# One ring of three PSUM banks for the score maxima and the transposes of the second attention

## The chip, the cores and the metric

One core of one Trainium2 chip runs the kernel. The metric is the device time of one launch in microseconds (us); the median of three runs stands for a kernel. TensorE (PE), VectorE (DVE), ScalarE (ACT) and GpSimd (POOL) run side by side and wait for each other through semaphores. PSUM has eight banks of 128 partitions x 512 fp32 values, and all results of TensorE land there.

## The reference, cut to what matters

```python
# a first attention (16 heads, S = 1024, B = 2), then a block with a second, causal attention and a mixture of experts
h = _rmsnorm(x, ln1_w)
qkv = jnp.einsum('bsh,oh->bso', h, wqkv)          # 16 query heads, 4 key and 4 value heads, 8 wide
q, k = _apply_rope(q, cos, sin), _apply_rope(k, cos, sin)
scores = jnp.einsum('bqhd,bkhd->bhqk', q, k) * scale
scores = jnp.where(causal[None, None], scores, jnp.finfo(scores.dtype).min)
probs = jax.nn.softmax(scores, axis=-1)
attn = jnp.einsum('bhqk,bkhd->bqhd', probs, v)
x = x + jnp.einsum('bso,ho->bsh', attn, wo)
h = _rmsnorm(x, ln2_w)                             # then gate, top 2 of 8 experts, and their sum
```

## The kernel before

The change is in the second attention. Its stage runs over `HEADS` = 8 heads J (one per batch and query head of a group; the four groups are done together), and each head over `FSTEPS` = 12 steps, one for each 128 keys by half of the queries. All engines follow the same order, written out by hand.

In a step TensorE issues, in this order:

- a pair of score matmuls into one of two `SC` slots (line 1541), which `exps` on ScalarE reads (line 672);
- the first half of the step's maxima pieces (`max_pieces`, line 1340, with a mask matmul on line 1343 where several groups share a piece);
- the second pair of score matmuls, and the second half of the pieces;
- the step's event, if `BESIDE` names one: a transpose or a small product, called a turn here (`beside`);
- in odd steps, two `weigh2` calls (probabilities times values into `PV`, line 1515).

A maxima piece computes scores for the **next** head with the queries along the partitions, so that VectorE can take each row's maximum over up to 512 columns (`reduce_pieces`, lines 921 and 925). The maxima are needed before the next head's scores. A head has 38 pieces. `SHARE` = (4, 3, 2, 2, 4, 4, 4, 4, 4, 3, 2, 2) puts them beside the steps of heads 1 to 6. Head 0 has 65 (`FIRST`), since it also finishes its own second half of the queries, and head 7 has none.

Pieces alternate between the two banks of `MX`. Piece n waits until VectorE has reduced piece n - 2:

```python
if n >= 2:
    pe.wait_ge(s["m2red"], n - 1)
o = MX[:, n % 2, 0:groups * w]
```

Every turn uses the one bank `XP`. Before a turn, `taken(*in_xp)` waits until the turn before it has been read. The turns are `qa` and `qb` (queries without and with their maxima; read by ScalarE, lines 547 and 551), `out` (the attention's output, turned back at line 1522; ScalarE first copies `PV` out in `sums2_out`, line 659, and VectorE reads the turn in `divide`, line 940), `kt`, `aot`, `wo2`, `h4`, `router`, `norm3`, `qkv` and, in head 0, `out_b` and `turn`. In heads 1 to 6 `qb` stands in step 0, `qa` in step 2, `out` of the head before in step 3, `qb` of the next head in step 4, `out` in step 6 and `qa` in step 8. `aot`, `wo2` and `h4` add turns to steps 5, 7, 9 and 10 of heads 4 and 5.

Of the kernel before, what the change touches and what calls it, by code (L numbers as in the profile page):

```python
# [114 lines left out]
def maxima_beside(J, step):  # L115

    if J == 0:
        own = sum(FIRST[:4])
        first = sum(FIRST[:step])
        return pieces(0, EARLY + first, EARLY + first + FIRST[step]) if step < 4 else pieces(1, first - own, first - own + FIRST[step])  # L120
    first = sum(SHARE[:step])
    return pieces(J + 1, first, first + SHARE[step]) if J + 1 < HEADS else []


def build(nc, a_x, Wq, bq, Wk, bk, Wv, bv, Wo, bo, ln1, ln2, wqkv, wo, gate, w13, w2, cin, wmod, rope, out):
    with ExitStack() as ctx:
# [316 lines left out]
        def _(act):  # L443
# [58 lines left out]
            def turned3(part):  # L502
                act.wait_ge(s["h3T"], part + 1)
                act.activation(HT2[:, :], XP[:, :], ACT.Copy, scale=lns[:, 0:1]).then_inc(s["h3c"], 1)
# [113 lines left out]
            def beside(kind, n, c):  # L618
                if kind == "qa":
                    q_turned(n, c, XP[:, :])  # L620
                if kind == "qb":
                    q_with_max(n, c, XP[:, :])
                if kind == "norm3":
                    turned3(n)
                if kind == "kt":
                    act.wait_ge(s["kz1"], 4)
                    act.wait_ge(s["kT"], 2 * n + c + 1)
                    keys_turned(n, c, XP[:, :])
                if kind == "aot":
                    act.wait_ge(s["aoT"], 2 * n + c + 1)  # L630
                    act.activation(AOT[:, c * CH:(c + 1) * CH], XP[:, :], ACT.Copy).then_inc(s["aoTc"], 1)
                if kind == "h4":
                    act.wait_ge(s["h4T"], 2 * n + c + 1)
                    act.activation(HT[n][:, c * CH:(c + 1) * CH], XP[:, :], ACT.Copy, scale=lns[:, 1:2]).then_inc(s["h4Tc"], 1)
# [87 lines left out]
        def _(dve):  # L722
# [73 lines left out]
            def out_b(part):  # L796

                dve.wait_ge(s["opb"], part + 1)
                dve.wait_ge(s["fa"], part + 1)
                dve.scalar_tensor_tensor(out=FT[:, :], in0=XP[:, :], scalar=modc[:, 2, part // 2:part // 2 + 1],  # L800
                                         in1=FT[:, :], op0=ALU.mult, op1=ALU.add).then_inc(s["fb"], 1)

            def residual(part):
                dve.wait_ge(s["opT"], part + 1)
                o = X[:, part // 2, half_of(part), :]
                tt(o, tiles(XP[:, :]), o, ALU.add).then_inc(s["x1"], 1)
# [5 lines left out]
            def rotate(n):  # L812

                b, t = n // 4, 2 * (n % 4)
                half = HD // 2
                dve.wait_ge(s["qkv"], n + 1)
                if n >= 2:
                    dve.wait_ge(s["qk"], n - 1)
                src = XP[:, 0:2 * QKV].rearrange("p (t n) -> p t n", t=2)
# [93 lines left out]
            def reduce_pieces(some):  # L913
                for n, t, g, groups, masked, k0, w in some:
# [4 lines left out]
                    src = MX[:, n % 2, 0:groups * w]  # L919
# [103 lines left out]
            def beside(kind, n, c):  # L1023
# [9 lines left out]
                if kind == "kt":  # L1033
                    dve.wait_ge(s["kz1"], 4)
                    dve.wait_ge(s["kT"], 2 * n + c + 1)
                    keys_turned(n, c, XP[:, :])
                if kind == "wo2":
                    own = half_of(c)
                    dve.wait_ge(s["wo2"], 2 * n + c + 1)
                    tt(H2[n][:, own, :], tiles(XP[:, :]), H2[n][:, own, :], ALU.add).then_inc(s["h2b"], 1)  # L1040
                if kind == "router":
                    dve.wait_ge(s["lg"], n + 1)
                    dve.tensor_copy(L8[:, :, :], XP[:, 0:NT * E].rearrange("p (t e) -> p t e", e=E)).then_inc(s["lgx"], 1)
# [101 lines left out]
        def _(pe):  # L1145
# [29 lines left out]
            def out_part(part, first):  # L1175

                pe.wait_ge(s["norm"], part * PAIRS + first + 4)
                for p in range(first, first + 4):
                    ins = mm(XP[:, :], wos[:, p, :], AT[:, part % 2, p, :], start=(p == first), stop=(p == first + 3))  # L1179
                ins.then_inc(s["opb" if first else "opa"], 1)  # L1180

            def turn_out_part(part):
                pe.wait_ge(s["fb"], part + 1)
                turn_rows(XP, FT[:, :].rearrange("p (t d) -> p t d", d=128)).then_inc(s["opT"], 1)

            def turn_norm3(part):
                pe.wait_ge(s["hn"], part + 1)
                turn_rows(XP, XN[:, 1, :, :]).then_inc(s["h3T"], 1)

            def qkv(n):  # L1190
                pe.wait_ge(s["h3c"], n // 2 + 1)
                for i in range(2):
                    t = 2 * (n % 2) + i
                    ins = mm(XP[:, i * QKV:(i + 1) * QKV], HT2[:, t * 128:(t + 1) * 128], WQKVT[:, 0:QKV], start=True, stop=True)
# [131 lines left out]

            def max_pieces(some):
                for n, t, g, groups, masked, k0, w in some:
# [108 lines left out]
            def beside(kind, n, c):  # L1437
                if kind == "out_b":
# [7 lines left out]
                if kind == "qa":  # L1446
                    turn_q(n, c, XP)
                if kind == "qb":
                    turn_q_with_max(n, c, XP)
                if kind == "out":  # L1450
                    turn_out(n, c)
                if kind == "kt":
                    pe.wait_ge(s["ks"], n + 1)
                    turn_keys(n, c, XP)
                if kind == "aot":
                    pe.wait_ge(s["ao"], (n + 1) * 2 * HPG)
                    turn_rows(XP, AO[n][:, half_of(c), :]).then_inc(s["aoT"], 1)
                if kind == "wo2":
                    pe.wait_ge(s["aoTc"], 2 * n + c + 1)
                    for t in range(HALF):  # L1460
                        i = c * HALF + t
                        ins = mm(XP[:, t * 128:(t + 1) * 128], AOT[:, i * 128:(i + 1) * 128], WOT[:, :], start=True, stop=True)
                    ins.then_inc(s["wo2"], 1)
                if kind == "h4":
                    pe.wait_ge(s["hn"], 4 + 2 * n + c + 1)
                    turn_rows(XP, XN[:, c, :, :]).then_inc(s["h4T"], 1)
                if kind == "router":
                    pe.wait_ge(s["h4Tc"], 2 * n + 2)
                    for t in range(NT):
                        ins = mm(XP[:, t * E:(t + 1) * E], HT[n][:, t * 128:(t + 1) * 128], gates[:, :], start=True, stop=True)  # L1470
                    ins.then_inc(s["lg"], 1)

            def taken(kind, n, c):

                if kind == "out_a":
                    pe.wait_ge(s["fa"], n + 1)
                if kind == "out_b":
                    pe.wait_ge(s["fb"], n + 1)
                if kind == "turn":
                    pe.wait_ge(s["x1"], n + 1)  # L1480
                if kind == "norm3":
                    pe.wait_ge(s["h3c"], n + 1)
                if kind == "qkv":
                    pe.wait_ge(s["rope"], n + 1)
                if kind == "qa":
                    pe.wait_ge(s["qta"], 2 * n + c + 1)
                if kind == "qb":
                    pe.wait_ge(s["qtb"], 2 * n + c + 1)
                if kind == "out":
                    pe.wait_ge(s["ao"], 2 * n + c + 1)  # L1490
                if kind == "kt":
                    pe.wait_ge(s["kTa"], 2 * n + c + 1)
                    pe.wait_ge(s["kTd"], 2 * n + c + 1)
                if kind == "aot":
                    pe.wait_ge(s["aoTc"], 2 * n + c + 1)
                if kind == "wo2":
                    pe.wait_ge(s["h2b"], 2 * n + c + 1)
                if kind == "h4":
                    pe.wait_ge(s["h4Tc"], 2 * n + c + 1)
                if kind == "router":  # L1500
                    pe.wait_ge(s["lgx"], n + 1)
# [17 lines left out]
            def turn_out(J, c):  # L1519
                pe.wait_ge(s["ov"], J * 2 + c + 1)  # L1520
                for t in range(4):
                    ins = pe.transpose(XP[:, t * 128:(t + 1) * 128], OV[:, t * 128:(t + 1) * 128], ident)
                ins.then_inc(s["ovt"], 1)

            in_xp = ("out_a", 3, 0)
            for J in range(HEADS):
                b = J // HPG
                for step in range(FSTEPS):
# [29 lines left out]
            taken(*in_xp)  # L1558
# [85 lines left out]
```

## Time and profile before

| | |
|---|---|
| median of 3 runs | 1267.98 us (1266.4 to 1269.69) |
| profiled execution | 1267.21 us, its span 1265.5 us |
| TensorE busy | 1186.7 us (94%) |
| VectorE, ScalarE, GpSimd busy | 777.5, 602.5, 623.4 us |
| mean granted TensorE clock | 0.975 |

The first attention fills the span up to about 743 us. The second attention's steps follow, to 1076.8 us, and then the experts. In the trace a row of PE is one or more merged matmuls and a row of PEld merged weight loads. A bracket behind a row gives the idle time before it and what ended that. Matmuls overlap in the pipeline, so the busy share of PE counts many of its short waits as busy; the weight load of a matmul that waits for a semaphore shows the moment of release.

### The profile page before, as it was taken

Reading aid. Unit: us, or ns where it says so; the run is one execution under the profiler, and the core shown is the slowest. Engines: PE = TensorE matmul, PEld = TensorE weight load, DVE = VectorE, ACT = ScalarE, POOL = GpSimd, SP = SyncE. Lnnn points to the kernel's source line nnn. Section 1 sums busy time; section 2 is a strip of 40 time slices with the busy share of each in tenths; the row PEclk is TensorE's granted clock in tenths of the full one; section 3 lists DMA queues with packets and bytes.
Section 4 is the critical chain, followed back from the end, with each engine's and each line's share of the span. In section 5 each row is a group of like instructions: output and inputs, shape, how many; then the busy total and the mean of one; then the engine's idle time right before and its main releaser. Section 6 shows DMA issues by size and latency. Waiting matters only on the chain.

```text
span 1265.5 us, 17968 instructions
## 1 busy us (share of the span) xinstructions
PE 1186.7 (94%) x6664; PEld 639.3 (51%) x6664; DVE 777.5 (61%) x1372; ACT 602.5 (48%) x874; POOL 623.4 (49%) x457
## 2 busy tenths in 40 slices
PE   5899999999999999999999778899999998999897
PEld 3454444445544454454545344555555553665564
DVE  6666666656665576565666356767777670455455
ACT  2245655444654456544456514466666556432121
POOL 1388887768986789887789800221122112000000
PEclk9699999999999999999999879999999999999999
DMA  6000000000000000000000000000000000000000
GB/s 190 1 2 1 2 1 2 1 1 1 1 1 1 2 1 1 1 2 1 2 1 2 1 0 1 1 1 1 1 2 1 2 1 1 1 1 7 10 2 17
DMA packets 9334, 8.33 MB, mean 7 GB/s; under 512 B 3104, under 2 KB 8736, under 8 KB 8992
## 3 DMA queue, kind: packets, MB, share of 16 engines
q1 hardware_dynamic: 9248, 7.19, 1.9%
q8 instruction: 53, 0.87, 0.3%
q14 instruction: 33, 0.27, 0.1%
HBM read 6.01 MB, written 1.05 MB: 6 GB/s over the span
## 4 chain that ended last, share of the span: by engine, by line
PE 83%; DVE 6%; issue 4%; POOL 3%; ACT 2%; DMA 0%; SPq 0%; ACTq 0%; POOLq 0%; DVEq 0%
PE SC L1289 18%; PE PV L1300 17%; PE MX L1263 6%; PE PV L1515 6%; PE MX L1340 6%; PE SC L1541 5%; PE SC L1571 4%; PE SC L1572 4%; PE MX L1582 4%; POOL TS L404 3%; PE XP L1246 2%; PE XP L1307 2%; PE XP L1179 2%; DVE M L925 2%; DVE MC L845 2%
## 5 line engine op out<-in xcount | busy, mean ns | idle before, releaser
L404 POOL TENSOR_TENSOR TS<-TS,P 128x1024 f32<-128x1024 f32 x192 | 457.2, 2381 | 82.9 <-ACT P L514 61.5
L845 DVE TENSOR_REDUCE MC<-MX 128x2 f32<-128x1024 f32 x246 | 301.4, 1225 | 166.6 <-PE MX L1263 162.5
L514 ACT ACTIVATE P<-SC 128x1024 f32<-128x1024 f32 x256 | 249.1, 1023 | 201.5 <-PE SC L1289 199.6
L1300 PE MATMUL PV<-P,V 128*64 128x512 f32 x1024 | 246.4, 602 | 0.0
L1289 PE MATMUL SC<-QHL,KK 64*128 64x512 f32 x1024 | 165.3, 401 | 0.0
L925 DVE TENSOR_REDUCE M<-MX 128x1 f32<-128x512 f32 (+2 forms) x176 | 114.9, 687 | 63.9 <-PE MX L1343 31.2
L418 POOL TENSOR_SCALAR_AFFINE_SELECT P<-P 128x256 f32<-128x256 f32 x64 | 26.1, 408 | 228.6 <-ACT P L672 228.6
L1300 PEld LDWEIGHTS PV<-P,V 128*64 128x64 f32 x1024 | 64.9, 136 | 118.2 <-issue 91.5
L672 ACT ACTIVATE P<-SC 128x1024 f32<-128x1024 f32 (+1 forms) x96 | 88.2, 953 | 74.3 <-PE SC L1541 74.3
L1263 PE MATMUL MX<-KK,QHL 64*128 64x512 f32 x492 | 112.6, 453 | 4.4 <-DVE MC L845 3.5
L1289 PEld LDWEIGHTS SC<-QHL,KK 64*128 64x128 f32 x1024 | 94.2, 186 | 42.6 <-issue 24.8
L401 POOL TENSOR_TENSOR TS<-P 128x1024 f32<-128x1024 f32 x32 | 75.8, 2368 | 67.9 <-ACT P L514 67.9
L1289 PE MATMUL SC<-QHL,KL 64*128 64x512 f32 x512 | 101.3, 392 | 0.0
L1289 PE MATMUL SC<-MWB,OM 64*128 64x512 f32 x512 | 101.0, 390 | 0.0
L1263 PEld LDWEIGHTS MX<-KK,QHL 64*128 64x128 f32 x492 | 46.8, 186 | 102.8 <-DVE MC L845 56.0
L707 ACT ACTIVATE P<-SC 128x512 f32<-128x512 f32 x64 | 38.2, 598 | 126.8 <-PE SC L1572 126.6
L921 DVE CUSTOM_DVE_ANT_0 TS<-MX,tri 128x384 f32<-128x384 f32 (+1 forms) x128 | 76.2, 622 | 32.7 <-PE MX L1340 31.1
L727 DVE TENSOR_TENSOR P<-P,SC 128x512 f32<-128x512 f32 x64 | 43.9, 687 | 78.2 <-ACT P L707 78.0
L672 ACT ACTIVATE AT<-SC 128x512 f32<-128x512 f32 (+2 forms) x96 | 61.1, 670 | 51.9 <-PE SC L1541 51.3
L1340 PE MATMUL MX<-QHL,QTA 128*128 128x512 f32 (+3 forms) x192 | 67.6, 407 | 15.3 <-DVE M L925 9.6
L1582 PEld LDWEIGHTS MX<-W2T,P 128*128 128x128 f32 x512 | 61.3, 192 | 20.2 <-DVE P L727 16.8
L1571 PE MATMUL SC<-AT,W13T 128*128 128x512 f32 x128 | 66.7, 603 | 3.3 <-DVE P L727 3.3
(230 smaller groups left out, 1517.5 us busy)
## 6 DMA issues: line engine op xcount, KB each, us to landing
W13T<-in_L_ffn_w SPq DMA_DIRECT2D x1, 2048.0 KB, 8.0
X<-in_L_attn_x SPq DMA_DIRECT2D x2, 512.0 KB, 5.6
W2T<-in_L_ffn_w SPq DMA_DIRECT2D x1, 1024.0 KB, 9.8
MWB<-MR SPq DMA_DIRECT2D x64, 2.0 KB
out<-TS SPq DMA_DIRECT2D x4, 256.0 KB, 2.3
wqs<-in_L_attn_Wq SPq DMA_DIRECT2D x1, 512.0 KB, 4.2
wos<-in_L_attn_Wo SPq DMA_DIRECT2D x1, 512.0 KB, 5.4
AT<-in_L_wmod SPq DMA_DIRECT2D x1, 384.0 KB, 4.5
```

The lines of the kernel that those rows point to most:

```text
L404: pool.tensor_tensor(TS[:, U % 2, :], TS[:, U % 2, :], buf1(kt), ALU.add).then_inc(s["sum"], 1)
L514: act.activation(buf1(kt), SCW[:, kt % 2, :], ACT.Exp, scale=DK ** -0.5).then_inc(s["exp"], 1)
L672: act.activation(PX[step % 4][:, 2 * hh:2 * hh + 2, off:CH], SC[:, n % 2, :, off:CH], ACT.Exp, scale=HD ** -0.5).then_inc(s["exp2"], 1)
L845: dve.tensor_reduce(MC[:, i % 2, :, i // 2], place(T, i), AX_X, ALU.max).then_inc(s["mred"], 1)
L921: ins = dve.tensor_tensor_reduce(out=junk[:, n % 2, 0:w], in0=src, in1=tri[:, CH - w:CH].bitcast(F32), scale=1.0, scalar=-3.0e38, op0=ALU. ...
L925: ins = dve.tensor_reduce(M2[:, t, g:g + groups, k], src.rearrange("p (g q) -> p g q", g=groups), AX_X, ALU.max)
L1263: ins = mm(o[:, h, :], QH[T % QBUFS][own, t * 128:(t + 1) * 128], KK[b][own, kc * CH:(kc + 1) * CH], start=True, stop=True)
L1289: ins = mm(SC[:, kt % 2, h, :], k, q[own, :], start=(term == 0), stop=(term == 3))
L1300: ins = mm(PV[64 * h:64 * h + 64, :], V1[b][:, kt, :], buf1(kt)[:, h * CH:(h + 1) * CH], start=(kt == 0), stop=(kt == NT - 1))
L1340: ins = mm(o[:, k, :], QTA[:, t * 128:(t + 1) * 128], KT[J // HPG][g + k][:, k0:k0 + w], start=k == 0, stop=groups == 1)
L1571: mm(SC[:, t % 2, 0, :], W13T[:, e, f * 128:(f + 1) * 128], HT[b][:, c * CH:(c + 1) * CH], start=True, stop=True)
L1582: ins = mm(MX[:, c, t * 128:(t + 1) * 128], G[:, c, f, t * 128:(t + 1) * 128], W2T[:, e, f * D:(f + 1) * D], start=(f == 0), stop=(f == 1))
```

## The change

Both banks of `MX` and the bank `XP` form one ring. `ring()` walks through the heads and steps in TensorE's order, first the pieces of a step and then its turns, and gives use k the bank k % 3. Whoever writes or reads a piece or a turn asks `bank(use)`. Before each use TensorE calls `claim(use)`, which waits until the last use of that same bank, three uses ago, has been read, be it a piece (`m2red`) or a turn (`taken`). `divide` on VectorE gets one more wait, for the end of the `divide` before. Matmuls, their sizes and their order stay, as do the orders of the other engines.

```diff
+def ring():
+    where, k = {}, 0
+    for J in range(HEADS):
+        for step in range(FSTEPS):
+            for use in [piece[0] for piece in maxima_beside(J, step)] + BESIDE.get((J, step), []):
+                where[use] = k % 3
+                k += 1
+    return where
...
+        def bank(use):
+            i = WHERE.get(use, 2 if isinstance(use, tuple) else use % 2)
+            return XP[:, :] if i == 2 else MX[:, i, :]
...
             def divide(J, c):
                 dve.wait_ge(s["ovt"], J * 2 + c + 1)
-                x4 = XP[:, :].rearrange("p (t g r) -> p t g r", t=4, g=NG)
+                if J * 2 + c:
+                    dve.wait_ge(s["ao"], J * 2 + c)
+                x4 = bank(("out", J, c)).rearrange("p (t g r) -> p t g r", t=4, g=NG)
...
+            held = [None, None, ("out_a", 3, 0)]
+            def claim(use):
+                i = WHERE[use]
+                if isinstance(held[i], tuple):
+                    taken(*held[i])
+                elif held[i] is not None:
+                    pe.wait_ge(s["m2red"], held[i] + 1)
+                held[i] = use
...
-                    if n >= 2:
+                    if n >= EARLY:
+                        claim(n)
+                    elif n >= 2:
                         pe.wait_ge(s["m2red"], n - 1)
-                    o = MX[:, n % 2, 0:groups * w].rearrange("p (g q) -> p g q", g=groups)
+                    o = bank(n)[:, 0:groups * w].rearrange("p (g q) -> p g q", g=groups)
...
                     for event in BESIDE.get((J, step), []):
-                        taken(*in_xp)
+                        claim(event)
                         beside(*event)
-                        in_xp = event
...
-            taken(*in_xp)
+            for use in held:
+                taken(*use)
```

All other lines of the diff put `bank(...)` in the place of `XP` or `MX` in the functions named above.

## Rows read from the trace of the kernel before

**Rows 1.** The page, the chain of work that ended last, by engine.

```profile
PE 83%; DVE 6%; issue 4%; POOL 3%; ACT 2%; DMA 0%; SPq 0%; ACTq 0%; POOLq 0%; DVEq 0%
```

**Rows 2.** Waits, 740 to 1080 us: total us, times, longest.

```profile
PEld MX L1340 <- DVE M L925: 43.5, 91, 2.3
...
PEld MX L1340 <- DVE M L921: 12.6, 36, 0.8
...
PE MX L1340 <- DVE M L925: 10.0, 20, 2.0
```

**Rows 3.** Windows of heads 0, 3 and 7: PE, PEld, DVE, ACT, POOL busy, clock.

```profile
743.00:811.50 68.50, 54.56 (x264) 30.11 (x262) 47.97 (x124) 23.83 (x33) 8.67 (x20) 0.96 0.00 1
...
889.00:926.40 37.40, 35.70 (x227) 21.04 (x223) 27.20 (x73) 21.59 (x30) 6.49 (x16) 1.00 0.00 1
...
1044.70:1076.80 32.10, 25.91 (x181) 12.90 (x178) 1.10 (x4) 20.87 (x29) 6.48 (x16) 0.95 0.00 1
```

**Rows 4.** Waits, 889 to 926.4 us, one head.

```profile
PEld MX L1340 <- DVE M L925: 4.4, 11, 0.5
...
PEld MX L1340 <- DVE M L921: 1.2, 4, 0.5
```

**Rows 5.** Timeline of the weight loads: start, us, what, [idle before, releaser].

```profile
901.85 0.19 PEld L1340 LDWEIGHTS MX<-KL,QTA 128*128 128x128 f32 x1 [0.53 <-DVE M L925]
902.44 0.19 PEld L1340 LDWEIGHTS MX<-KL,QTA 128*128 128x128 f32 x1 [0.41 <-DVE M L925]
...
905.90 0.19 PEld L1340 LDWEIGHTS MX<-KL,QTA 128*128 128x128 f32 x1 [0.41 <-DVE M L925]
...
913.29 0.19 PEld L1340 LDWEIGHTS MX<-KK,QTA 128*128 128x128 f32 x1 [0.41 <-DVE M L925]
...
917.58 0.19 PEld L1340 LDWEIGHTS MX<-KK,QTA 128*128 128x128 f32 x1 [0.29 <-DVE M L921]
919.88 0.19 PEld L1340 LDWEIGHTS MX<-KL,QTA 128*128 128x128 f32 x1 [0.49 <-DVE M L925]
...
929.17 0.19 PEld L1340 LDWEIGHTS MX<-KK,QTA 128*128 128x128 f32 x1 [0.18 <-DVE M L925]
```

**Rows 6.** Timeline of the matmuls in the same head.

```profile
902.78 0.60 PE L1313 MATMUL XP<-ident,QSJ 128*128 128x128 f32 x4
...
906.33 0.86 PE L1515 MATMUL PV<-AT,V 128*32 128x256 f32 x16
...
910.59 0.63 PE L1522 MATMUL XP<-ident,OE 128*128 128x128 f32 x4 [0.63 <-ACT OE L659]
...
913.67 1.92 PE L1515 MATMUL PV<-P,V 128*32 128x512 f32 x16
...
917.92 0.60 PE L1313 MATMUL XP<-ident,QSJ 128*128 128x128 f32 x4
```

**Rows 7.** Timeline of VectorE in the same head.

```profile
901.10 2.57 DVE L925 TENSOR_REDUCE M<-MX 128x1 f32<-128x512 f32 x4 [1.95 <-PE MX L1340]
904.56 2.57 DVE L925 TENSOR_REDUCE M<-MX 128x4 f32<-128x512 f32 x4 [0.88 <-PE MX L1343]
...
911.95 1.97 DVE L925 TENSOR_REDUCE M<-MX 128x1 f32<-128x512 f32 x3
```

**Rows 8.** Timeline of ScalarE: the copy of the sums, and of a turn.

```profile
909.85 0.59 ACT L659 ACTIVATE OE<-PV 128x512 f32<-128x512 f32 x1
...
930.08 0.60 ACT L551 ACTIVATE MWB<-XP 128x512 fp32r<-128x512 f32 x1 [0.43 <-PE XP L1313]
```

**Rows 9.** Timeline of head 0, VectorE and the matmuls.

```profile
748.33 1.97 DVE L925 TENSOR_REDUCE M<-MX 128x4 f32<-128x512 f32 x3 [0.45 <-PE MX L1343]
...
749.42 3.59 PE L1179 MATMUL XP<-AT,wos 128*128 128x512 f32 x8
...
808.57 3.00 PE L1515 MATMUL PV<-P,V 128*32 128x512 f32 x16
```

**Rows 10.** Window behind head 0's last pieces: matmul busy, clock, DMA.

```profile
808.50:811.50 3.00, 3.00 (x18) 0.56 0.00 0
```

More of the change, by code:

```diff
@@ L503, in turned3 @@
                 act.wait_ge(s["h3T"], part + 1)
-                act.activation(HT2[:, :], XP[:, :], ACT.Copy, scale=lns[:, 0:1]).then_inc(s["h3c"], 1)
+                act.activation(HT2[:, :], bank(("norm3", part, 0)), ACT.Copy, scale=lns[:, 0:1]).then_inc(s["h3c"], 1)
             def exps(U, kt):
@@ L799, in out_b @@
                 dve.wait_ge(s["fa"], part + 1)
-                dve.scalar_tensor_tensor(out=FT[:, :], in0=XP[:, :], scalar=modc[:, 2, part // 2:part // 2 + 1],
+                dve.scalar_tensor_tensor(out=FT[:, :], in0=bank(("out_b", part, 0)), scalar=modc[:, 2, part // 2:part // 2 + 1],
                                          in1=FT[:, :], op0=ALU.mult, op1=ALU.add).then_inc(s["fb"], 1)
@@ L805, in residual @@
                 o = X[:, part // 2, half_of(part), :]
-                tt(o, tiles(XP[:, :]), o, ALU.add).then_inc(s["x1"], 1)
+                tt(o, tiles(bank(("turn", part, 0))), o, ALU.add).then_inc(s["x1"], 1)
             def residual_stats(part):
@@ L818, in rotate @@
                     dve.wait_ge(s["qk"], n - 1)
-                src = XP[:, 0:2 * QKV].rearrange("p (t n) -> p t n", t=2)
+                src = bank(("qkv", n, 0))[:, 0:2 * QKV].rearrange("p (t n) -> p t n", t=2)
                 q4 = src[:, :, 0:NQK].rearrange("p t (h d) -> p t h d", d=HD)
@@ L918, in reduce_pieces @@
                     k = 0 if masked else 1
-                    src = MX[:, n % 2, 0:groups * w]
+                    src = bank(n)[:, 0:groups * w]
                     if masked and groups == 1:
@@ L1035, in beside @@
                     dve.wait_ge(s["kT"], 2 * n + c + 1)
-                    keys_turned(n, c, XP[:, :])
+                    keys_turned(n, c, bank((kind, n, c)))
                 if kind == "wo2":
@@ L1177, in out_part @@
                 pe.wait_ge(s["norm"], part * PAIRS + first + 4)
+                o = bank(("out_b", part, 0)) if first else XP[:, :]
                 for p in range(first, first + 4):
-                    ins = mm(XP[:, :], wos[:, p, :], AT[:, part % 2, p, :], start=(p == first), stop=(p == first + 3))
+                    ins = mm(o, wos[:, p, :], AT[:, part % 2, p, :], start=(p == first), stop=(p == first + 3))
                 ins.then_inc(s["opb" if first else "opa"], 1)
@@ L1183, in turn_out_part @@
                 pe.wait_ge(s["fb"], part + 1)
-                turn_rows(XP, FT[:, :].rearrange("p (t d) -> p t d", d=128)).then_inc(s["opT"], 1)
+                turn_rows(bank(("turn", part, 0)), FT[:, :].rearrange("p (t d) -> p t d", d=128)).then_inc(s["opT"], 1)
             def turn_norm3(part):
                 pe.wait_ge(s["hn"], part + 1)
-                turn_rows(XP, XN[:, 1, :, :]).then_inc(s["h3T"], 1)
+                turn_rows(bank(("norm3", part, 0)), XN[:, 1, :, :]).then_inc(s["h3T"], 1)
             def qkv(n):
@@ L1193, in qkv @@
                     t = 2 * (n % 2) + i
-                    ins = mm(XP[:, i * QKV:(i + 1) * QKV], HT2[:, t * 128:(t + 1) * 128], WQKVT[:, 0:QKV], start=True, stop=True)
+                    ins = mm(bank(("qkv", n, 0))[:, i * QKV:(i + 1) * QKV], HT2[:, t * 128:(t + 1) * 128], WQKVT[:, 0:QKV], start=True, stop=True)
                 ins.then_inc(s["qkv"], 1)
@@ L1325, in turn_q_with_max, with taken @@
                 turn_stack(o, QSJ[:, :, :, :].bitcast(F32), c).then_inc(s["tb"], 1)
+            def taken(kind, n, c):
+                if kind == "out_a":
+                    pe.wait_ge(s["fa"], n + 1)
+                if kind == "out_b":
+                    pe.wait_ge(s["fb"], n + 1)
+                if kind == "turn":
+                    pe.wait_ge(s["x1"], n + 1)
+                if kind == "norm3":
+                    pe.wait_ge(s["h3c"], n + 1)
+                if kind == "qkv":
+                    pe.wait_ge(s["rope"], n + 1)
+                if kind == "qa":
+                    pe.wait_ge(s["qta"], 2 * n + c + 1)
+                if kind == "qb":
+                    pe.wait_ge(s["qtb"], 2 * n + c + 1)
+                if kind == "out":
+                    pe.wait_ge(s["ao"], 2 * n + c + 1)
+                if kind == "kt":
+                    pe.wait_ge(s["kTa"], 2 * n + c + 1)
+                    pe.wait_ge(s["kTd"], 2 * n + c + 1)
+                if kind == "aot":
+                    pe.wait_ge(s["aoTc"], 2 * n + c + 1)
+                if kind == "wo2":
+                    pe.wait_ge(s["h2b"], 2 * n + c + 1)
+                if kind == "h4":
+                    pe.wait_ge(s["h4Tc"], 2 * n + c + 1)
+                if kind == "router":
+                    pe.wait_ge(s["lgx"], n + 1)
+            held = [None, None, ("out_a", 3, 0)]
[6 more added lines that the diff above has]
+                held[i] = use
             def max_pieces(some):
@@ L1437, in beside @@
             def beside(kind, n, c):
+                o = bank((kind, n, c))
                 if kind == "out_b":
@@ L1469, in beside @@
                     for t in range(NT):
-                        ins = mm(XP[:, t * E:(t + 1) * E], HT[n][:, t * 128:(t + 1) * 128], gates[:, :], start=True, stop=True)
+                        ins = mm(o[:, t * E:(t + 1) * E], HT[n][:, t * 128:(t + 1) * 128], gates[:, :], start=True, stop=True)
                     ins.then_inc(s["lg"], 1)
[L1473 to L1501, printed above, removed]
             def weigh2(J, pvi):
@@ L1519, in turn_out @@
             def turn_out(J, c):
+                o = bank(("out", J, c))
                 pe.wait_ge(s["ov"], J * 2 + c + 1)
                 for t in range(4):
-                    ins = pe.transpose(XP[:, t * 128:(t + 1) * 128], OV[:, t * 128:(t + 1) * 128], ident)
+                    ins = pe.transpose(o[:, t * 128:(t + 1) * 128], OV[:, t * 128:(t + 1) * 128], ident)
                 ins.then_inc(s["ovt"], 1)
-            in_xp = ("out_a", 3, 0)
             for J in range(HEADS):
```

27 lines of the change are left out of this document (14 added, 13 removed).

## The prediction

> **What bounds the kernel now.** I read the page's chain of work first. TensorE carries 83% of it [rows 1], so a change pays where TensorE waits. Then I read the waits of the second attention, the only stage that the change touches. The largest of TensorE there are those for VectorE's maxima: 43.5, 12.6 and 10.0 us, some 147 waits [rows 2]. The reader is to see that piece n stands still until VectorE has reduced piece n - 2. The windows then say whether VectorE is itself the bound. In a usual head it is busy 27.2 of 37.4 us [rows 3], so it isn't on the average: it is late only in bursts, four pieces at a time, and idles between them. In head 0 it is busy 48.0 of 68.5 us, and for long stretches without a gap. Head 7 has no pieces (VectorE is busy 1.1 us). Last I read the timelines of one head, step by step.
>
> These waits aren't worth their sum. One head shows 4.4 + 1.2 us of them [rows 4], but that is idle time of the weight loads, and part of it lies under matmuls that still stream. I count instead by how far the next fixed work (a score pair, a weighing) moves.
>
> **The change part by part.** *The pieces.* Call the pieces of a step p1 to p4 and their reductions r1 to r4. In step 4, VectorE begins r1 at 901.10, and its four take 2.57 us [rows 7]. p3 is loaded at 901.85, just behind r1; p4 at 902.44, just behind r2; the turn follows at 902.78 [rows 5, 6]. So the reductions release one piece each 0.59 us, and a piece holds TensorE for 0.34 us after its release (902.78 - 902.44).
>
> With three banks p3 waits for no reduction of its own step. p4 waits for r1 and goes where p3 was. What comes next depends on the step:
>
> - *A turn follows (steps 0, 4 and 8).* The turn takes the bank of p2 and waits for r2. It starts where p4 did. Gain: 902.78 - 902.44 = 0.34 us in step 4, 917.92 - 917.58 = 0.34 in step 8, and in step 0, from the load at 929.17, some 0.3 (its turn follows as closely). Together 1.0 us.
> - *No turn (steps 5 and 7).* The weighing comes straight behind p4, at 906.33 and 913.67 behind the loads at 905.90 and 913.29 [rows 5, 6]. p4 is now released one reduction earlier: 0.6 us each, 1.2 together. Step 5 can keep step 4's 0.34 as well: its own r1 starts when p1 is there (904.56, after 0.88 us of idleness [rows 7]), so it moves along.
> - *Step 6.* Its turn `out` waits for ScalarE's copy of the sums (909.85, 0.59 us), and starts at 910.59 after an idle 0.63 us [rows 6, 8]. A bank more can't help here: gain 0. What was won before stays, since that copy follows the step's own exponentials, which follow its scores.
> - *Steps with two or three pieces (9, 10, 11, 1, 2, 3).* The turn of step 8 has taken the third bank, so in step 9 the second piece waits for r4 of step 8, and only the wait of the third piece (load at 919.88, 0.49 us idle [rows 5]) partly goes. I take 0.25 us for all six, between 0 and the 0.49 that this one load shows, twice (1.0).
>
> That makes 1.0 + 1.2 + 0.25 = 2.45 us a head, and 14.7 for heads 1 to 6. In heads 4 and 5, steps 5 and 7 hold a turn too, so each gains 0.34 and not 0.6: minus 4 x 0.26 = 1.0.
>
> *Head 0.* Here VectorE is often the bound, and only what starts it earlier counts. In step 0, `out_b` begins at 749.42, behind p7 [rows 9]. In the ring it needs the bank of p5. r5 is the first of the three reductions at 748.33, each 0.66 us, and the 0.45 us of idleness before it goes, since p5 no longer waits for r3. Its end comes at 748.33 + 0.66 - 0.45 = 748.54, so the turn gains 0.8 us, and VectorE waits for exactly this turn. In the last step five pieces and no turn stand before the weighing at 808.57: 0.6. Between them I count three of the steps with a turn at 0.34, where VectorE has a gap to fill: 1.0. Together 2.4 us, with 0.8 and 4.5 as bounds (the first turn alone; all twelve steps at 0.34 with the 0.45 on top).
>
> *The waits that are new.* A piece may now wait for a turn's reader. Where VectorE reads the turn (`out`, `qkv`, `wo2`, `out_b`, `turn`, `router`), that reading stands ahead of the next step's r1 in its queue, and it was r1 that the third piece waited for before. So it costs nothing. Where ScalarE reads it, the copy starts when the turn has landed (the turn itself ended the idle time before the copy at 930.08) and takes 0.60 [rows 8], while the third piece comes behind a score pair and two pieces. From the turn at 902.78 (0.60 us, then the copy) it is over at 904.0, in new times 903.7. The third piece of step 5 comes after 904.5, for r1 begins at 904.56 less 0.34 and p2 and a score pair follow. Cover: 0.8 us. In step 1 it is thinner, some 0.3 us, as the pieces are shorter. If it were gone, a piece would stand for at most one copy, 0.60 us, and behind it the scores, the weighing and then the exponentials. I take 0. The extra wait of `divide` asks for work that ended several steps ago: 0, with 0.1 us x 15 as its upper end if the extra wait took as long as one of the smallest gaps, off the chain in any case.
>
> *Head 7, the first attention and the experts:* 0; their banks and waits are the same, but for looser waits between head 7's turns, which wait for ScalarE anyway.
>
> Sum: 14.7 - 1.0 + 2.4 = 16.1 us. The profiled execution took 1267.21 us (span 1265.5), 0.8 under the median of the runs, so the forecast is 1267.98 - 16.1 = 1251.9, rounded to **1252 us**.
>
> *The clock.* Behind head 0's last pieces TensorE ran with a mean granted clock of 0.56, so mostly at its lower level of 1.2 GHz, and the weighing took 3.00 us [rows 9, 10] where one of the same shape took 1.92 at full clock [rows 6]. Before it TensorE had stood for VectorE. Fewer stands could save that 1.1 us, and a shifted schedule could lose as much at another place. I take 0, plus or minus 3.
>
> The Trainium skill ("TensorE: Matmul & The Clock Gate", "A second HAM failure mode: psum-queue depth-cycling") tells of a kernel that cycled through PSUM banks, and whose many short idle times kept the clock falling. By that rule a kernel that cycles through three banks would run slower than one where TensorE stands less often. The trace doesn't bear it out for the usual head: the granted clock is 1.00 in it, with all its short waits [rows 3].
>
> **The rivals.**
>
> *More than forecast.* If p4 found r1 done too, the usual head would lose nearly its whole wait. At most that is the 5.6 us of [rows 4]; less the part under streaming matmuls I put it at 4.5. That gives 6 x 4.5 + 2.4 = 29 us, so 1239. Against it: r1 begins only when p1 is there, and lasts 0.64 us, about as long as p2, the score pair and p3 stream.
>
> *The gain is given back.* Each step's scores also wait for the exponentials two slots ago, and `out` for ScalarE's copy. If these set the pace, only their own delays count: in the chain TensorE would wait for ScalarE where it waited for VectorE, and the time would stay at 1265 to 1270. For it: the idle 0.63 us before `out`. Against it: ScalarE is busy 21.6 of 37.4 us [rows 3], and its work starts when the scores arrive. The Trainium skill (same page, "HAM oscillation — how this bites in real kernels") reports a kernel to which PSUM double-buffering gave no further gain. By that rule the time is the old one, 1268; there the waits were for DMA, and in this trace they are for the very reads that free a bank.
>
> *Slower: a ring that waits for ScalarE.* Three turns a head are read by ScalarE with a third piece close behind (`qb`, `qb`, `qa`). If ScalarE came to them late, behind two exponentials, pieces would stand, VectorE would idle, and the head would grow. To eat 2.45 us, each of the three must hold its piece 0.8 us beyond its cover, so come 1.1 to 1.6 us late. At 1.5 us beyond cover the time would be 1267.98 - 16.1 + 18 x 1.5 = 1279. Against it: the copy at 930.08 follows its turn at once [rows 8].
>
> *That the change doesn't do what it says* is excluded: the third piece of a step had only `m2red` to wait for, and that wait goes.
>
> **How the numbers follow.** The forecast has 0.70, with its own range of 1244 to 1260 (head gain 1.5 to 3.5 us, head 0 0.8 to 4.5, the clock 3). More than forecast: 0.12. Given back: 0.12. Slower: 0.06. A measurement of this kernel can tell about 0.3%, 3.8 us, from no change. So faster is 0.70 + 0.12 = 0.82, the same 0.12, slower 0.06. The range reaches from near the first rival to 1262, short of the other two (0.18 left out).
>
> **What would show it.** The usual head falls from 37.4 to about 35.0 us. The third piece of a four-piece step has no wait behind a reduction, and the fourth a single one. The waits for the maxima fall from 66 us to about half. Waits of line 1340 for ScalarE's copies stay near zero. VectorE's idle time in a usual head falls from 10.2 to about 7.8 us. Head 7 keeps its 32.1 us. The prediction is wrong if the turns of step 4 and 8 don't move up to the place of p4's load, if step 6's `out` gives the gain back, or if the clock of the usual head leaves 1.00.

## The result and the profile after

| | before | after |
|---|---|---|
| median | 1267.67 us (1266.4 to 1269.69, 4 runs) | 1246.34 us (1244.45 to 1248.21, 4 runs) |
| ratio, 95% interval | | 0.9827 [0.9809, 0.9846] |
| span of the profiled execution | 1265.5 us | 1243.1 us |

The change saves 21.3 us, 1.7%; 16.1 were forecast, and the forecast of 1252 us is 5.7 us too high. Each ratio, here and below, is taken against runs of the kernel before on the same occasion. In the lines of the changed kernel a piece is line 1405, a score pair 1577, a reduction 944 or 940, a weighing 1551.

TensorE still carries the chain of work that ended last, as in [rows 1]:

```profile
PE 84%; DVE 6%; issue 4%; ACT 2%; POOL 2%; DMA 0%; SPq 0%; ACTq 0%; DVEq 0%; POOLq 0%
```

The waits of the second attention, 740 to 1052 us (total us, times, longest), answer to [rows 2]. First the weight loads, then the matmuls:

```profile
PEld MX L1405 <- DVE M L944: 10.1, 28, 1.4
...
PEld MX L1559 <- DVE M L944: 7.0, 5, 1.4
PEld XP L1405 <- DVE M L944: 3.6, 12, 0.5
...
PEld XP L1405 <- DVE M L940: 3.3, 10, 0.9
...
PEld MX L1405 <- DVE M L940: 2.3, 10, 0.3
...
PE MX L1559 <- ACT OE L678: 7.2, 9, 2.1
PE MX L1559 <- DVE M L944: 3.3, 3, 1.1
...
PE MX L1405 <- DVE M L944: 1.7, 3, 1.2
```

The pieces waited 66 us in the three rows before; in these they wait 10.1 + 3.6 + 3.3 + 2.3 + 1.7 = 21.0 (21.7 with the smallest rows of that kind, where the same view before has 67.2). Part has moved to the turns, which waited for no reduction before: `out` (line 1559) has 10.3 us in the two rows shown, and all turns together 27.4. So the waits for the maxima of pieces and turns fell from 67.2 to 49.1 us. No row has a piece waiting for ScalarE's copy of a turn.

Head 3 by itself, loads of weights, answers to [rows 5]. The first two rows are p4 and the turn of step 4, the third is p4 of step 5:

```profile
891.57 0.19 PEld L1405 LDWEIGHTS XP<-KL,QTA 128*128 128x128 f32 x1 [0.29 <-DVE M L944]
...
892.17 0.42 PEld L1335 LDWEIGHTS MX<-ident,QSJ 128*128 128x128 f32 x4 [0.41 <-DVE M L944]
...
894.76 0.19 PEld L1405 LDWEIGHTS MX<-KL,QTA 128*128 128x128 f32 x1 [0.30 <-DVE M L944]
```

VectorE in the same steps (answers to [rows 7]):

```profile
890.83 0.69 DVE L944 TENSOR_REDUCE M<-XP 128x1 f32<-128x512 f32 x1 [1.94 <-PE XP L1405]
891.44 1.28 DVE L944 TENSOR_REDUCE M<-MX 128x1 f32<-128x512 f32 x2
892.63 0.68 DVE L944 TENSOR_REDUCE M<-XP 128x1 f32<-128x512 f32 x1
894.01 0.69 DVE L944 TENSOR_REDUCE M<-MX 128x4 f32<-128x512 f32 x1 [0.70 <-PE MX L1408]
```

The reader is to see that r1 begins at 890.83, p4 is released at 891.57 behind r1 (before, p3 was), and the turn at 892.17 behind r2, where p4 stood. VectorE's four reductions of step 4 still take about 2.5 us, but its gap between steps 4 and 5 shrinks from 0.88 to 0.70 us. The windows of heads 0, 3 and 7 (length, busy us of PE, PEld, DVE, ACT and POOL, clock, DMA) answer to [rows 3]:

```profile
746.00:807.00 61.00, 52.51 (x261) 29.41 (x260) 45.61 (x124) 22.70 (x30) 8.62 (x20) 0.97 0.00 1
879.20:913.70 34.50, 32.96 (x226) 20.75 (x222) 26.31 (x72) 21.64 (x30) 6.45 (x16) 1.00 0.00 1
1023.80:1052.00 28.20, 22.81 (x160) 11.41 (x160) 1.10 (x4) 19.49 (x27) 6.46 (x16) 1.00 0.01 1
```

The next table is worked out from the start of the first score matmul of each head in the traces (head 7 up to its last score matmul). It holds the experiments as well.

| us | head 0 | 1 | 2 | 3 | 4 | 5 | 6 | 7 |
|---|---|---|---|---|---|---|---|---|
| before | 67.2 | 39.6 | 37.9 | 37.4 | 39.5 | 41.7 | 37.0 | 28.1 |
| after | 61.2 | 36.8 | 35.3 | 34.6 | 37.8 | 38.0 | 34.3 | 26.5 |
| after, once more | 63.1 | 37.3 | 35.3 | 34.6 | 37.8 | 38.0 | 34.3 | 28.0 |
| ring, old wait kept | 70.6 | 40.0 | 38.3 | 37.9 | 40.1 | 40.5 | 37.6 | 26.6 |
| ring in head 0 alone | 61.3 | 39.3 | 37.8 | 37.4 | 39.5 | 40.0 | 37.1 | 26.5 |
| ring in heads 1 to 7 alone | 69.7 | 36.7 | 35.4 | 34.6 | 37.8 | 38.0 | 34.3 | 26.5 |
| short reductions, before | 55.5 | 35.3 | 33.9 | 33.3 | 35.7 | 35.9 | 33.1 | 26.5 |
| short reductions, ring | 49.1 | 35.1 | 33.7 | 33.1 | 35.4 | 35.7 | 32.9 | 26.5 |
| late copies, before | 68.3 | 45.9 | 43.5 | 42.2 | 43.8 | 46.8 | 42.1 | 30.1 |
| late copies, ring | 64.5 | 44.9 | 43.2 | 40.9 | 43.7 | 46.1 | 40.3 | 32.4 |

And the steps of head 3, between the first score matmuls of neighbouring steps (us):

| step | 0 | 1 | 2 | 3 | 4 | 5 | 6 | 7 | 8 | 9 | 10 | 11 |
|---|---|---|---|---|---|---|---|---|---|---|---|---|
| before | 3.42 | 2.59 | 1.39 | 3.72 | 3.04 | 3.98 | 3.85 | 4.55 | 2.75 | 3.90 | 1.19 | 3.02 |
| after | 3.20 | 2.35 | 1.40 | 3.71 | 2.76 | 3.39 | 3.86 | 3.95 | 2.46 | 3.55 | 1.19 | 2.78 |
| late copies, before | 3.43 | 3.60 | 1.63 | 7.23 | 3.07 | 3.99 | 3.86 | 4.55 | 2.74 | 3.89 | 1.19 | 3.01 |
| late copies, ring | 3.22 | 4.05 | 1.40 | 5.67 | 2.76 | 4.35 | 3.86 | 3.95 | 2.47 | 5.18 | 1.19 | 2.78 |
| `out` in step 7, ring | 3.21 | 2.34 | 1.40 | 3.71 | 2.76 | 3.39 | 2.20 | 5.59 | 2.46 | 3.54 | 1.19 | 2.79 |

### The profile page after: what moved, and what is told of

It is laid out like the page before. It is cut to its first block, busy times and chain, and to the rows that moved or that the text cites. A ratio compares the mean times of both kernels' runs of the same rounds, so it can differ in the third digit from the quotient of the medians.

```text
span 1243.1 us, 17983 instructions
## 1 busy us (share of the span) xinstructions
PE 1170.2 (94%) x6664; PEld 638.8 (51%) x6664; DVE 769.7 (62%) x1372; ACT 602.4 (48%) x874; POOL 622.5 (50%) x457
## 4 chain that ended last, share of the span: by engine, by line
PE 84%; DVE 6%; issue 4%; ACT 2%; POOL 2%; DMA 0%; SPq 0%; ACTq 0%; DVEq 0%; POOLq 0%
PE SC L1311 19%; PE PV L1322 18%; PE MX L1285 6%; PE PV L1551 5%; PE SC L1577 5%; PE SC L1607 4%; PE SC L1608 4%; PE MX L1618 4%; PE MX L1405 3%; PE XP L1329 3%; PE XP L1268 3%; PE XP L1201 2%; DVE M L944 2%; POOL TS L423 2%; DVE MC L864 2%
## 5 line engine op out<-in xcount | busy, mean ns | idle before, releaser
L944 DVE TENSOR_REDUCE M<-MX 128x1 f32<-128x512 f32 (+2 forms) x119 | 77.9, 683 | 41.8 <-PE MX L1408 21.1
L746 DVE TENSOR_TENSOR P<-P,SC 128x512 f32<-128x512 f32 x64 | 43.8, 686 | 78.3 <-ACT P L726 78.1
L1618 PEld LDWEIGHTS MX<-W2T,P 128*128 128x128 f32 x512 | 61.3, 192 | 20.3 <-DVE P L746 16.8
L1607 PE MATMUL SC<-AT,W13T 128*128 128x512 f32 x128 | 66.6, 602 | 3.3 <-DVE P L746 3.3
L1608 PE MATMUL SC<-AT,W13T 128*128 128x512 f32 x128 | 66.2, 599 | 0.0
L1618 PE MATMUL MX<-W2T,P 128*128 128x128 f32 x512 | 62.5, 275 | 2.8 <-DVE P L746 2.8
```

Source lines behind the costliest of these rows:

```text
L944: ins = dve.tensor_reduce(M2[:, t, g:g + groups, k], src.rearrange("p (g q) -> p g q", g=groups), AX_X, ALU.max)
L1607: mm(SC[:, t % 2, 0, :], W13T[:, e, f * 128:(f + 1) * 128], HT[b][:, c * CH:(c + 1) * CH], start=True, stop=True)
L1608: mm(SC[:, t % 2, 1, :], W13T[:, e, FFN + f * 128:FFN + (f + 1) * 128], HT[b][:, c * CH:(c + 1) * CH], start=True, stop=True).then_inc(s[" ...
L1618: ins = mm(MX[:, c, t * 128:(t + 1) * 128], G[:, c, f, t * 128:(t + 1) * 128], W2T[:, e, f * D:(f + 1) * D], start=(f == 0), stop=(f == 1))
```

## The experiments

**1. Is it the wait or the banks?** The ring's banks, with the old wait put back.

```diff
                     if n >= EARLY:
                         claim(n)
-                    elif n >= 2:
+                    if n >= 2:
                         pe.wait_ge(s["m2red"], n - 1)
```

> The three banks are used in turn as in the changed kernel, but each piece still waits for the reduction two pieces before it as well. My theory (the gain is the reduction that the third bank spares a piece): the time is that of the kernel before, 1267.7 us, within 3 us. A rival, that the gain comes from the turns, which no longer share one bank, or from the clock: 1255 us or less.

Measured: 1270.4 us, ratio 1.0033 [1.0021, 1.0045]. The whole gain is gone, so it was the wait of the pieces, neither the banks nor the turns. The time is within the 3 us allowed, but 3.2 us above the runs of the kernel before beside it, and clear of them: heads 1 to 4 and 6 are 0.4 to 0.6 us longer than before (head 3: 37.9 for 37.4), 0.06 us in each step whose pieces wait for reductions. The banks' order and a second wait for each piece are what differs there; the second wait is the likely cause, but wasn't tried alone.

**2 and 3. Which heads gain?** The ring in a part of the heads; the other heads alternate between the banks of `MX`, with turns in `XP`, as before.

```diff
-                where[use] = k % 3
+                where[use] = k % 3 if J == 0 else 2 if isinstance(use, tuple) else use % 2
```

(In the second kernel the condition is `J > 0`. In both, the last uses of the banks are waited for at the end of the stage, pieces too.)

> The ring in head 0 alone; heads 1 to 7 use the banks as before. The prediction said 2.4 us for head 0: 1265.3 us. The two traces show head 0 at 67.2 us before and 61.2 after, 6.0 us, of which some 1.1 to 1.7 us may be a stretch at the lower clock that went away. If the trace is right: 1261.7 to 1263.4 us.

> The ring in heads 1 to 7 alone; head 0 uses the banks as before. The prediction said 13.7 us: 1254 us. The traces show 16.4 us for heads 1 to 6 and 1.6 for head 7, with two stretches at the lower clock gone that are worth 1.7 us at most each: 1250 to 1253 us. If the two parts add up, this gain and that of the ring in head 0 alone make 21.3 us, within 3.

Measured: head 0 alone 1259.59 us, 0.9949 [0.9936, 0.9961], 7.6 us less. Heads 1 to 7 alone 1251.1 us, 0.9873 [0.9859, 0.9887], 16.1 us less, as expected; head 0 alone is 2.1 us under what was expected from the two traces. The parts add up to 23.8, within the 3 us of 21.3. The prediction's 13.7 us for heads 1 to 6 was near, its 2.4 for head 0 was not. Heads 1 to 6 with two banks and without a stretch at the lower clock (second experiment) take 39.3 + 37.8 + 37.4 + 39.5 + 40.0 + 37.1 = 231.1 us, and in the changed kernel 216.8: 14.3 us by the ring. Head 7 is 26.5 us either way, so there is nothing in it.

**4. The changed kernel once more, for the clock.**

> The changed kernel once more, for the clock. If the missing stretches at the lower clock in heads 0, 5 and 7 come from the change, this trace shows at most one such stretch in the second attention again. If they fall by chance, their number and places differ from the first trace, and runs with the lower mean clock are 1.5 to 3 us longer. Time 1246.3 us, within 2.

Measured: 1243.89 us, 0.9822 [0.9806, 0.9837], 2.4 us under the 1246.3 where 2 were allowed. Windows of TensorE at its lower level of 1.2 GHz (length, busy us, clock, DMA): before, in heads 0, 5 and 7:

```profile
768.00:771.00 3.00, 3.00 (x16) 0.50 0.03 5
...
1000.00:1003.00 3.00, 3.00 (x16) 0.50 0.00 0
1061.50:1064.50 3.00, 3.00 (x12) 0.50 0.00 0
```

and in the repeated run of the changed kernel, in heads 0 and 7:

```profile
759.80:762.80 3.00, 3.00 (x12) 0.50 0.00 0
766.60:769.60 3.00, 3.00 (x18) 0.50 0.02 5
...
1039.70:1042.70 3.00, 3.00 (x12) 0.50 0.00 0
```

The first trace of the changed kernel has one such stretch in the second attention (at 803.7 us), the repeated one four (the fourth at 804.0), as the kernel before. So the stretches that the first trace lacked are no sure effect of the change: the same kernel has head 0 at 61.2 and 63.1 us, and head 7 at 26.5 and 28.0. The one at 1000 us is in no other trace of the first four experiments, ring or not. Yet a difference may remain in head 0: its four traces with two banks (before, experiments 1, 3 and 12) show 2, 2 (each twice as long), 4 and 2 stretches; its six with the ring and full reductions 1, 1, 3, 2, 2 and 3. Counting the long ones double, that is one stretch fewer on the average, worth 1.0 to 1.7 us. Ten traces don't settle it, and over all executions the whole kernel's mean granted clock hardly differs: 0.973 in 35 of the kernel before, 0.974 in nine of the changed one. Within the repeated kernel it does tell the runs apart, as the chance account had it: 1247.3 and 1247.6 us at 0.971, 1242.3 to 1243.9 at 0.977 and 0.978.

**5 and 6. A faster reader in place of the third bank.** Each reduction reads only 128 of its columns, divided among its groups (the maxima of the others are left out).

```diff
-                        ins = dve.tensor_tensor_reduce(out=junk[:, n % 2, 0:w], in0=src, in1=tri[:, CH - w:CH].bitcast(F32),
+                        ins = dve.tensor_tensor_reduce(out=junk[:, n % 2, 0:128], in0=src[:, 0:128], in1=tri[:, CH - w:CH - w + 128].bitcast(F32),
...
-                        ins = dve.tensor_reduce(M2[:, t, g:g + groups, k], src.rearrange("p (g q) -> p g q", g=groups),
+                        ins = dve.tensor_reduce(M2[:, t, g:g + groups, k],
+                                                src.rearrange("p (g q) -> p g q", g=groups)[:, :, 0:max(1, 128 // groups)],
                                                 AX_X, ALU.max)
```

> The kernel before, with each reduction of a maxima piece cut to the first 128 of its columns (the other columns' maxima are left out), so that VectorE needs some 0.2 to 0.3 us for a piece and not 0.6. If the reductions are what the pieces waited for, this alone gives the kernel before about what the ring gave and the rest of the stall: 4.5 us a head and 6 to 9 us in head 0, so 1230 to 1236 us. If the score pairs or ScalarE set the pace as well: 1245 us or more.

> The changed kernel with the same short reductions (the other columns' maxima are left out). Theory: with a fast reader two banks are enough, and the ring is worth nothing: the same time as the kernel before with short reductions, within 2 us. Rival, that the ring gains by more than the reader's time (turns apart, schedule): still 5 us or more faster than that.

Measured: 1226.53 us (0.9681 [0.9663, 0.9698]) with two banks and 1219.43 us (0.9626 [0.961, 0.9642]) with the ring. A reduction now takes 0.29 us, where it took 0.687 (groups by line: busy us, mean ns, idle before; the kernel before, then the short reductions with two banks):

```profile
L925 DVE TENSOR_REDUCE M<-MX 128x1 f32<-128x512 f32 x128 | 84.3, 687 | 30.8 <-PE MX L1340 30.1
...
L925 DVE TENSOR_REDUCE M<-MX 128x1 f32<-128x128 f32 x128 | 35.0, 291 | 51.5 <-PE MX L1341 50.5
```

Both expectations fell for the whole kernel: 3.5 us below the first one's range, and a gain of 7.1 us by the ring where 2 at most were expected. The heads tell why. In heads 1 to 6 the ring gains only 0.2 to 0.3 us each with a fast reader, 1.5 together, for 14.3 with the full reductions: there nine tenths of its gain stand for VectorE's time for a piece. In head 0 it gains 6.4. Some of that is the clock (one stretch at 793.9 us, in the last step, with two banks, none with the ring). Without the last step it is 4.1 us (48.4 for 44.3), and the full reductions give 4.2 without step 3, where a stretch differs there. The two banks still wait there, by the view of the waits from 741 to 797 us:

```profile
PEld MX L1341 <- DVE M L925: 9.2, 15, 2.0
...
PEld MX L1341 <- DVE M L921: 2.2, 7, 0.5
```

The longest of them is for a short reduction that has to stand behind other work of VectorE, the residual and the statistics of the norm (lines 727, 746 and 749; first the weight load, then VectorE):

```profile
793.02 0.19 PEld L1341 LDWEIGHTS MX<-QHL,QTA 128*128 128x128 f32 x1 [2.02 <-DVE M L925]
```

```profile
790.78 0.69 DVE L727 TENSOR_TENSOR X<-XP,X 128x512 f32<-128x512 f32 x1
791.51 0.87 DVE L746 BATCH_NORM_STATS2 BN<-X 128x6 f32<-128x128 f32 x4
792.41 0.38 DVE L749 BATCH_NORM_AGGREGATE MV<-BN 128x2 f32<-128x6 f32 x4
```

With the ring, the largest wait of the pieces that is left is for the rotation of the new queries and keys (line 849), 743 to 792 us:

```profile
PEld MX L1406 <- DVE V L849: 2.0, 2, 1.1
```

So in head 0 the third bank also lets TensorE run ahead while VectorE does its other work.

**7 and 8. Late copies: the rival of the slower side, made to happen.** Three further copies on ScalarE, one behind the other, ahead of each copy of `qa` and `qb` (the ring's edit; with two banks they read `XP[:, :]`).

```diff
+                if kind in ("qa", "qb"):
...
+                    for _ in range(3):
+                        lag[0] += 1
+                        act.activation(RD[:, :], bank((kind, n, c)), ACT.Copy).then_inc(s["lag"], 1)
+                        act.wait_ge(s["lag"], lag[0])
                 if kind == "qa":
```

> The kernel before, with three further copies on ScalarE ahead of each copy of the query turns (qa and qb) in the second attention, each waiting for the one before, so that the turn's bank is free some 2 us later. This prices the copies' work on ScalarE and the later queries alone: 0 to 15 us over the kernel before.

> The changed kernel with the same three further copies. In the prediction the ring would make pieces wait for ScalarE once it comes later than the cover, 0.8 us in step 5 and 0.3 in step 1. At some 2 us more, each of about three turns a head should hold a piece 1.2 to 1.7 us: 18 x 1.2 to 1.7 = 22 to 31 us over what the copies cost the kernel before, so the ring would lose to the two banks. If the later copies are hidden in the ring too, the difference of the two stays at 21 us.

Measured: 1301.27 us (1.0282 [1.0258, 1.0306]) with two banks and 1294.0 (1.0216 [1.0199, 1.0233]) with the ring. The copies cost the two banks 34.8 us, far over my 15, and the ring 47.7 to 50.1. Both kernels also have more time at the lower clock in the second attention: eight stretches with two banks, for four before, and ten with the ring, counting long ones by their length.

The rival's mechanism is there. In head 3 of the ring a piece stands for ScalarE (matmuls, then ScalarE's further copies):

```profile
901.81 0.44 PE L1414 MATMUL MX<-KL,QTA 128*128 128x384 f32 x1 [1.45 <-ACT QTS L570]
```

```profile
899.27 1.86 ACT L645 ACTIVATE RD<-MX 128x512 f32<-128x512 f32 x3 [0.28 <-PE MX L1344]
901.16 0.60 ACT L570 ACTIVATE QTS<-MX 128x512 fp32r<-128x512 f32 x1
```

Steps 1, 5 and 9 grow by 1.70, 0.96 and 1.63 us, 4.3 a head, as expected (3.6 to 5.1). What I had left out is that the two banks lose there too, though no piece of theirs waits for ScalarE. In step 1 (2.59 to 3.60 us) the next score pair waits for exponentials that stand behind the copies. In step 3 `out` waits for the copy of the sums, which stands behind them as well, and this one the ring has alike. The first three rows are head 3 with two banks, the last two with the ring:

```profile
908.46 0.50 PE L1550 MATMUL SC<-QTS,QHL 128*128 128x256 f32 x2 [0.94 <-ACT P L681]
...
913.57 0.68 PE L1531 MATMUL XP<-ident,OE 128*128 128x128 f32 x4 [2.32 <-ACT OE L668]
914.18 3.22 PE L1524 MATMUL PV<-P,V 128*32 128x512 f32 x16
```

```profile
907.84 0.63 PE L1568 MATMUL MX<-ident,OE 128*128 128x128 f32 x4 [2.24 <-ACT OE L687]
908.40 1.71 PE L1560 MATMUL PV<-P,V 128*32 128x512 f32 x16
```

Step 3 is longer with two banks (7.23 us for 5.67) only because the weighing behind `out` fell into a stretch at the lower clock (granted clock 0.50 from 914.2 to 917.2 us) and took 3.22 us for 1.71. In head 4, where neither kernel has such a stretch, step 3 takes 5.68 us in both, and the whole head 43.8 and 43.7: of the ring's 1.7 us there, 0.1 is left. In head 3, less that stretch, nothing is left of its 2.8. So in a usual head 2 us of lateness eat the ring's gain, as the rival said. The verdict for the whole kernel was wrong all the same: the ring keeps 7.3 us. Head 0 gives half of it (68.3 for 64.5 us). Heads 1, 3 and 6 give another 4, with that stretch in it, and head 7 takes 2.3 back, where the ring has more time at the lower clock. Head 6 has no `qa` in step 8, so its step 9 doesn't grow (3.5 us).

**9 to 12. What bounds it now, and can it be had for more?** The turn `out` (J, 0) is moved from step 6 to the end of step 7 (9, and in the kernel before 12); also `out` (J - 1, 1) from step 3 to step 4 (10); or one piece from step 8 to step 6 (11).

```diff
-    BESIDE[J, 6] = [("out", J, 0)]
+    BESIDE.setdefault((J, 7), []).append(("out", J, 0))
...
-        BESIDE[J, 3] = [("out", J - 1, 1)]
+        BESIDE[J, 4] = [("out", J - 1, 1)]
...
-            BESIDE[J, 4] = [("qb", J + 1, 0)]
+            BESIDE[J, 4].append(("qb", J + 1, 0))
...
-SHARE = (4, 3, 2, 2, 4, 4, 4, 4, 4, 3, 2, 2)
+SHARE = (4, 3, 2, 2, 4, 4, 5, 4, 3, 3, 2, 2)
```

> The changed kernel with the turn out (J, 0) moved from the end of step 6 to the end of step 7, so that TensorE doesn't stand for ScalarE's copy of the sums. The ring can't help step 6, so the prediction had it gain nothing there; if that wait (0.92 us idle in a usual head, 2.1 in head 7) is on the chain, moving it gives 0.5 to 1.2 us a head, 4 to 10 us: 1235 to 1241 us. If VectorE's reductions of steps 4 to 7 set the pace instead, within 2 us of the changed kernel.

> As the run before, and the turn out (J - 1, 1) moved from the end of step 3 to the end of step 4, ahead of qb. In step 3 TensorE stands some 0.3 to 0.5 us for the same kind of copy, which itself waits behind the copy of qa. Theory: 0.3 us a head more in heads 1 to 7, 2 us below the run before. If the two turns of step 4 wait for reductions instead: no difference.

> The changed kernel with one maxima piece moved from step 8 to step 6 (SHARE 4,3,2,2,4,4,5,4,3,3,2,2), so that the piece fills the time in which TensorE stands for ScalarE's copy. Theory: step 6 keeps its length and step 8 loses a piece of some 0.2 to 0.4 us: 6 x 0.3 = 2 us less, 1243 us. If VectorE's later reductions hold up step 7 instead: the same time or 1 to 2 us more.

> The kernel before, two banks and XP, with out (J, 0) moved to the end of step 7. If the wait for ScalarE's copy and the waits for the reductions are apart, it gives the kernel before as much as it gives the ring. If in the old kernel the reductions would set step 6's length anyway (p4 waits for two of them), it gives less than half.

Measured: 9: 1240.69 us, 0.9795 [0.9779, 0.9811]; 10: 1241.27 us, 0.9786 [0.9773, 0.98]; 11: 1244.63 us, 0.9815 [0.9801, 0.983]; 12: 1264.59 us, 0.9979 [0.9968, 0.9989]. The ninth is the best by its median, 3.2 to 5.7 us under the changed kernel, at the low end of what was expected; the tenth can't be told from it, and the eleventh not from the changed kernel. In head 3 step 6 falls by 1.66 us and step 7 grows by 1.64. The view of the matmuls there, and VectorE's at the same time, show what takes the place of ScalarE's copy:

```profile
899.45 0.44 PE L1405 MATMUL MX<-KK,QTA 128*128 128x384 f32 x1 [0.61 <-DVE M L944]
900.05 0.66 PE L1559 MATMUL MX<-ident,OE 128*128 128x128 f32 x4 [0.16 <-DVE M L944]
```

```profile
897.51 0.68 DVE L944 TENSOR_REDUCE M<-XP 128x1 f32<-128x512 f32 x1
898.11 0.22 DVE L927 CAST QSJ<-qkr 128x128 fp32r<-128x128 f32 x1
...
898.71 1.28 DVE L944 TENSOR_REDUCE M<-MX 128x1 f32<-128x512 f32 x2
```

VectorE works without a gap of 0.1 us from 895.71 to 901.56, until it has read `out`. In the changed kernel it did so, with gaps of at most 0.12 us, from 896.98 to 903.17. So in a usual head it carries the chain in these steps, with `out` in either place. The gain comes from heads 4 to 7 (37.4, 37.8, 33.6 and 25.6 us for 37.8, 38.0, 34.3 and 26.5: 2.2 us together), above all from head 7, where VectorE has no pieces. In the tenth, step 3 gives 0.56 us and step 4 takes 0.60. In the eleventh, step 6 didn't keep its length: it grows by 0.34 us, and step 8 gives 0.48.

The twelfth asked whether the two waits are apart. By the medians the move gives the old kernel 3.1 us, about what it gives the ring, but the steps of its trace don't show it. Heads 4 to 7 take 40.4, 40.8, 36.3 and 25.6 us, 143.1 together, as in the second experiment without the move. Heads 6 and 7 gain and heads 4 and 5 lose as much: there step 7 already has a turn, and grows by 2.0 us with one bank for both turns, for 1.2 to 1.4 in the ring. Where the 3.1 us come from stays open.

## Why the prediction was right, and where its sizes were off

The forecast had the sign and the mechanism right; the time lies in the range. The range is given twice, as 1244 to 1260 and as reaching to 1262; the bounds of its own terms make 1240 to 1261.

- *What bounds it.* Right: experiment 1 takes the gain away with the old wait alone.
- *Turns in steps 0, 4 and 8,* 1.0 us a head: measured 0.22 + 0.28 + 0.29 = 0.79.
- *Steps 5 and 7,* 1.2: measured 0.59 + 0.60 = 1.19. *Step 6,* 0: measured -0.01. But its wait for ScalarE was not what set the pace: experiment 9 took it away, and head 3 stayed as long.
- *Steps with two or three pieces,* 0.25: measured 0.24 in step 1, 0.35 in step 9 and 0.24 in step 11, 0.83. This is the first term that was too small, by 0.6 us a head. I had let the second piece's wait for the step before stand for the whole step; where it binds, the last piece still loses its own wait.
- *Heads 4 and 5,* minus 1.0 together: without the lower clock they gain 1.7 and 2.0 us where head 3 gains 2.8, so minus 1.9. Step 5 gains 0.28 and step 7 0.15 to 0.23 there, less than the 0.34 taken.
- *Heads 1 to 6 together,* 13.7: measured 14.3. The sizes above cancel in part.
- *Head 0,* 2.4 with a bound of 4.5: this is the term that failed. Leaving out step 3, where a stretch at the lower clock differs, its steps are 4.2 us shorter (58.4 to 54.2 us), at least 0.47 us in each of steps 0, 1, 2, 4, 7, 8 and 10. Step 0 was sized well (0.84 us; 0.8 was put down, where the working's own times give 749.42 - 748.54 = 0.88). For the rest I took VectorE for the bound there and counted three middle steps at 0.34; most steps lose about 0.5 us, and the ring also covers VectorE's other work (experiments 5 and 6). With the ring in head 0 alone the whole kernel gains 7.6 us.
- *The clock,* 0 plus or minus 3. 14.3 + 4.2 = 18.5 us are seen in the steps, and 21.3 to 23.3 were measured. Between two traces with four stretches each (before, and after once more) the heads of the table add up to 328.4 and 308.4 us, 20.0 apart. The 1 to 3 us above that are of the size of one or two stretches at the lower clock: between the two traces of the changed kernel head 0 differs by 1.9 us with two, head 7 by 1.4 with one. So at most 1 to 3 us of the gain can be chance in the clock. Whether the ring makes the stretches rarer stays open.
- *The waits that are new,* 0: right, no piece waits for a ScalarE copy. *`divide`'s wait:* nothing in any step shows it; it wasn't tried alone.
- *The usual head's signs.* 34.6 us (35.0 said), VectorE idle 34.5 - 26.3 = 8.2 us of it (7.8 said), the clock 1.00. Head 7 keeps its time where no stretch falls in it, 26.5 us with either. The waits for the maxima were to fall from 66 us to about half: the pieces' fell to a third (21.7 of 67.2), those of pieces and turns together only to 49.1.

Of the rivals, "more than forecast" came half true, for a reason other than its own: head 0. p4 still waits for r1 (0.29 us at 891.57). The ring that waits for ScalarE exists, as experiment 8 shows, but not in this kernel; 2 us of lateness took the gain of a usual head away, and didn't turn the sign of the whole. The rule on queues that cycle through PSUM banks (the Trainium skill, "TensorE: Matmul & The Clock Gate", "A second HAM failure mode: psum-queue depth-cycling") didn't show: three banks in turn kept the usual head's clock at 1.00, and the mean of the whole kernel hardly moved (0.974 for 0.973).

## What to carry to other kernels

Where a producer and a reader alternate over two buffers and the reader is free on the average but late in bursts, a third buffer is worth at most one reading per burst: here 0.6 us where fixed work follows the burst, and 0.2 to 0.3 where another use of the ring follows. Where another buffer is idle most of the time it can be shared in the producer's order without a new wait, as long as its own readers come within the cover of the two uses that follow; readers 2 us late ate the gain of a usual head. Price it by how far the next fixed work moves, not by the sum of the idle times: 66 us of waits gave 18.5 to 20 us. Before a wait is moved off one engine, ask who else is full at that place: here 1.66 us won in a step was given back whole in the next.

## What the runs showed of the hardware

- With the ring's banks and a second wait ahead of each piece, a head of 38 pieces took 0.4 to 0.6 us more than with one wait and two banks (experiment 1), 0.06 us in each step whose pieces wait.
- Two executions of one kernel differ in the number of stretches at 1.2 GHz in one stage, 1 and 4. One cost 1.4 us in head 7, and two cost 1.9 in head 0; the spans were 1243.1 and 1245.5 us. A weighing that took 1.71 us took 3.22 in such a stretch.
- A reduction of 128 columns took 0.29 us and one of 512 columns 0.69, so cutting the columns to a quarter left 42% of the time.
